# Spreading a finish phase over the attention before it and the local layers behind it

**Profile.** One profiled execution on the slowest core, in us unless ns is written; L12 is line 12 of the kernel. 1 busy time (PEld: TensorE's weight loads), 2 busy tenths in 40 slices (PEclk: granted clock), 3 DMA queues, 4 the chain that ended last, 5 costly groups with the idle time before them and its releaser, 6 DMA issues. The chain is left out here.

```text
span 1654.1 us, 30523 instructions
## 1 busy us (share of the span) xinstructions
PE 1431.1 (87%) x10974; PEld 604.1 (37%) x10974; DVE 1278.8 (77%) x1505; ACT 1122.8 (68%) x1957; POOL 569.4 (34%) x476
## 2 busy tenths in 40 slices
PE   6679999999899999985677998888898888899875
PEld 3212222222122222211244555555555555555542
DVE  4579999999899999934478777777877777877843
ACT  3518888888788888885455666665566665566643
POOL 3303000000000000001376665656656656556510
PEclk9859999999999999997799999999999999999996
DMA  3951111111111110004011010100100100101001
GB/s 102 283 178 33 33 34 34 33 34 33 35 34 33 34 33 14 15 20 108 13 31 23 21 27 21 27 21 21 27 21 21 27 21 20 27 21 27 21 7 45
DMA packets 47772, 66.70 MB, mean 40 GB/s; under 512 B 9828, under 2 KB 21262, under 8 KB 47502
## 3 DMA queue, kind: packets, MB, share of 16 engines
q1 hardware_dynamic: 47629, 64.78, 14.5%
HBM read 24.26 MB, written 23.07 MB: 29 GB/s over the span
## 5 line engine op out<-in xcount | busy, mean ns | idle before, releaser
L610 DVE TENSOR_REDUCE row_max<-ps_max 128x1 f32<-128x1024 f32 x512 | 603.3, 1220 | 37.8 <-PE ps_max L645 33.7
L582 ACT ACTIVATE probs<-ps_score 128x512 f32<-128x512 f32 x1024 | 528.7, 604 | 89.3 <-PE ps_score L672 89.1
L645 PE MATMUL ps_max<-k_stack,q_stack 48*128 48x512 bf16 x1024 | 351.7, 399 | 11.5 <-PEq L84 7.0
L672 PE MATMUL ps_score<-q_stack,k_stack 51*128 51x512 bf16 x1024 | 310.3, 386 | 35.7 <-ACT probs L582 24.6
L686 PE MATMUL ps_out<-probs,v_slots 128*16 128x512 f32 x2048 | 273.6, 601 | 0.0
L1531 POOL TENSOR_TENSOR turned<-unit,table 128x1024 f32<-128x1024 f32 x64 | 156.5, 2445 | 301.1 <-DVE unit L1396 301.1
L672 PEld LDWEIGHTS ps_score<-q_stack,k_stack 51*128 51x128 bf16 x1024 | 76.3, 94 | 364.0 <-ACT probs L582 320.1
L506 POOL TENSOR_TENSOR max_parts<-zeros,row_max 128x16 bf16<-128x16 f32 x32 | 7.3, 230 | 581.6 <-DVE row_max L610 581.6
L1535 POOL TENSOR_TENSOR turn_sin<-unit,table 128x512 f32<-128x512 f32 x128 | 175.0, 1388 | 0.0
L1539 POOL TENSOR_TENSOR turned<-turned,turn_sin 128x1024 f32<-128x1024 f32 x64 | 151.8, 2371 | 5.0
L1276 ACT ACTIVATE probs_t<-ps_turn 128x1024 f32<-128x1024 f32 x64 | 65.6, 1025 | 102.9 <-PE ps_turn L1112 102.7
(11 more groups left out here) (159 smaller groups left out, 2186.7 us busy)
## 6 DMA issues: line engine op xcount, KB each, us to landing
v_mix<-v_aug SPq DMA_DIRECT2D x128, 130.0 KB, 2.3
part_rows<-qk_parts SPq DMA_DIRECT2D x48, 256.0 KB, 6.2
head_rows<-head_out SPq DMA_DIRECT2D x32, 256.0 KB, 2.1
q_stack<-part_rows SPq DMA_DIRECT2D x32, 192.0 KB, 3.7
k_stack<-part_rows SPq DMA_DIRECT2D x32, 192.0 KB, 4.5
x_tok<-in_L_attn_x_dram SPq DMA_DIRECT2D x8, 256.0 KB, 3.2
q_stack<-max_rows SPq DMA_DIRECT2D x128, 3.0 KB
numer<-head_rows SPq DMA_DIRECT2D x4, 512.0 KB, 4.9
```

The lines of the kernel that those rows point to most:

```text
L582: nc.scalar.activation(probs[:, n % RING, h], ps_score[slot % BANKS][:, :], ACT.Exp, scale=ATT_SCALE).then_inc(bank_read, 1)
L610: nc.vector.tensor_reduce(row_max[:, c, q, h:h + 1], ps_max[k % 2][:, :, :].rearrange("p a k -> p (a k)"), AX.X, ALU.max).then_inc(max_tak ...
L645: mm = nc.tensor.matmul(ps_max[k % 2][:, half, :], t["q_stack"][rows, 2 * j + pair, q * P:(q + 1) * P], t["k_stack"][rows, 2 * j + pair, h ...
L672: nc.tensor.matmul(ps_score[slot % BANKS][:, :], t["k_stack"][rows, 2 * j + pair, k * P:(k + 1) * P], t["q_stack"][rows, 2 * j + pair, c * ...
```

**Old kernel.**

| before | value |
|---|---|
| time, median of 3 runs | 1653.35 us (1653.08 to 1655.29) |
| the profiled execution's own time | 1655.98 us |
| its span | 1654.1 us |
| busy over the span | TensorE 1431.1 us (87%), VectorE 1278.8 (77%), ScalarE 1122.8 (68%), GpSimd 569.4 (34%) |
| busy in 240 to 400 us (attention) | TensorE 153.88, VectorE 153.51, ScalarE 141.91 of 160 us |
| busy in 716 to 746 us (last group) | TensorE 24.07, VectorE 0.71, ScalarE 26.62 of 30 us |
| busy in 1000 to 1200 us (local layers) | TensorE 177.80, VectorE 154.94, ScalarE 124.00, GpSimd 124.59 of 200 us |

**Computes.**

```python
h = _layernorm(x, axis=-1) * (1 + ca) + sa               # x: (4, 1024, 128)
x = x + ga * attention(h)                                # 16 heads of 8, full softmax, output through Wo, bo
h = _layernorm(x, axis=-1) * (1 + cb) + sb
x = x + gb * ffn(h)

def _layer(x, wqkv, qs, ksc, wo, lg, lb, w1, b1, w2, b2):    # ffn: two of these layers
    h = shift_token(x)                                   # the upper 64 channels move on by one token
    q, k, v = split(h @ wqkv)                            # 8 heads of 64
    q, k = rotary_xpos(l2norm(q) * qs, l2norm(k) * ksc)
    x = x + local_attention(q, k, v) @ wo                # windows of 64: own and the one before
    h = shift_token(x)
    h = (h - mu) / jnp.sqrt(var + 1e-05) * lg + lb
    a, g = jnp.split(h @ w1 + b1, 2, axis=-1)
    return x + (a * gelu(g)) @ w2 + b2
```

**Modification.** The finish phase is taken out as a phase. For batches 0 to 2 its chunks are finished during the attention of the next batch: three extra uses of the score banks per chunk (projection, centring, variance), at blocks 10, 14 and 17 of a group, with a guess of the inverse at block 8, the remaining operations on ScalarE and GpSimd. The last batch's two chunks are finished in the first slots of the local layers, in the buffers of the norm and gate work. The Fori loops over the middle batches are written out. In the local layers the token shift goes from VectorE copies to DMAs on SyncE's queue, and norm_mid takes three VectorE operations instead of four, with intermediate values in PSUM and half the squared reciprocal root from ScalarE. The diff, cut:

```diff
...
+    FIN_AT = 8
+    FIN_STEPS = (10, 14, 17)
...
+        def finishing(g, n, i, steps=FIN_STEPS):
+
+            b, time = g // NG, BLOCKS * (g % NG) + n
+            for h in range(2):
+                for step, block in enumerate(steps):
+                    if b and not i and time == BLOCKS * h + block:
+                        return 2 * (b - 1) + h, step
+            return None
...
+            def load_rows(m):
+
+                b, h = divmod(m, 2)
+                sp.wait_ge(out_placed[h], OUT_INC * NG * (b + 1) + 1)
+                after(sp, f_context, m)
+                for k, dst in enumerate((f_num, f_den)):
+                    sp.dma_start(dst[:, :], rows[k, :, :, m * CH:(m + 1) * CH]).then_inc(f_loaded, 16)
...
                     if not final:
                         place_rows(g + 1, (j + 1) % NG, 0)
                     place_out(b, g, j, 0)
                     if not last:
...
             batch(0, first=True)
-            with sp.Fori(1, B - 1) as b:
+            for b in range(1, B - 1):
...
+            def invert(m):
+
+                pool.wait_ge(f_guessed, m + 1)
+                nc.gpsimd.tensor_tensor(f_step[:, :], f_den[:, :], f_inv[:, :], ALU.mult).then_inc(f_stepped, 1)
+                pool.wait_ge(f_stepped, 3 * m + 1)
+                nc.gpsimd.tensor_scalar(f_step[:, :], f_step[:, :], -2.0, None, ALU.add).then_inc(f_stepped, 1)
+                pool.wait_ge(f_stepped, 3 * m + 2)
+                nc.gpsimd.tensor_tensor(f_inv[:, :], f_step[:, :], f_inv[:, :], ALU.mult).then_inc(f_stepped, 1)
+                pool.wait_ge(f_stepped, 3 * m + 3)
+                if m:
+                    pool.wait_ge(bank_ready, done("finish", m - 1, 0))
+                nc.gpsimd.tensor_tensor(f_ctx[:, :], f_num[:, :], f_inv[:, :], ALU.mult).then_inc(f_context, 1)
+
...
+            def norm(m):
+
+                b, at = m // 2, 1 + m % 2 * CH
+                pool.wait_ge(f_rstd_ready, m + 1)
+                nc.gpsimd.tensor_tensor(f_step[:, :], f_c[:, :], f_rstd[:, :], ALU.mult).then_inc(f_normed, 1)
+                pool.wait_ge(f_normed, m + 1)
+                nc.gpsimd.tensor_scalar(t["xa"][:, b, at:at + CH], f_step[:, :], t["mod"][:, 4, b:b + 1],
...
                     g = NG * b + j
+                    finish = b > 0 and j < 2
+                    m = 2 * (b - 1) + j
+                    if finish:
+                        invert(m)
                     if not (last and j == NG - 1):
-                        for c in range(2):
-                            negative_parts(g + 1, c)
+                        negative_parts(g + 1, 0)
+                    if finish:
+                        add_gated(m)
+                        square(m)
+                        norm(m)
+                    if not (last and j == NG - 1):
...
+            def guess_inverse(m):
+
+                act.wait_ge(f_loaded, 32 * m + 32)
+                after(act, f_context, m)
+                nc.scalar.activation(f_inv[:, :], f_den[:, :], ACT.Ln).then_inc(f_logged, 1)
+                act.wait_ge(f_logged, m + 1)
+                nc.scalar.activation(f_inv[:, :], f_inv[:, :], ACT.Exp, scale=-1.0).then_inc(f_guessed, 1)
...
+            def finish(m, step):
+
+                b, bank = m // 2, bank_of("finish", m, step)
+                act.wait_ge(bank_ready, done("finish", m, step))
+                if step == 0:
+                    act.wait_ge(ga_ready, 1)
+                    after(act, f_added, m)
+                    nc.scalar.activation(f_gated[:, :], bank[:, :], ACT.Identity, scale=t["minus_ga"][:, b:b + 1],
+                                         bias=t["ga_bias"][:, b:b + 1]).then_inc(bank_read, 1)
+                elif step == 1:
+                    after(act, f_normed, m)
+                    nc.scalar.activation(f_c[:, :], bank[:, :], ACT.Copy).then_inc(bank_read, 1)
+                else:
+                    after(act, f_normed, m)
+                    nc.scalar.activation(f_rstd[:, :], bank[:, :], ACT.Ln, bias=t["eps_col"][:, :]
+                                         ).then_inc(bank_read, 1)
+                    act.wait_ge(bank_read, done("finish", m, step))
+                    nc.scalar.activation(f_rstd[:, :], f_rstd[:, :], ACT.Exp, scale=-0.5).then_inc(f_rstd_ready, 1)
...
+                            if turned(g, n, i):
+                                keep_rows(*turned(g, n, i))
+                            if finishing(g, n, i):
+                                finish(*finishing(g, n, i))
+                            act.wait_ge(bank_ready, done("score", g, n, i))
+                            nc.scalar.activation(probs[:, n % RING, h], bank_of("score", g, n, i)[:, :], ACT.Exp,
                                                  scale=ATT_SCALE).then_inc(bank_read, 1)
+                            if finishing(g, n, i, (FIN_AT,)):
+                                guess_inverse(finishing(g, n, i, (FIN_AT,))[0])
...
+            def free_bank(*use):
+
+                if place[use] >= BANKS:
+                    pe.wait_ge(bank_read, place[use] - BANKS + 1)
...
+            def finish(m, step):
+
+                free_bank("finish", m, step)
+                if step == 0:
+                    pe.wait_ge(f_context, m + 1)
+                    weights, moving = t["wo"], f_ctx[:, :]
+                elif step == 1:
+                    pe.wait_ge(f_added, m + 1)
+                    weights, moving = t["center"], t["x_t"][:, m * CH:(m + 1) * CH]
+                else:
+                    pe.wait_ge(f_squared, m + 1)
+                    weights, moving = t["mean"], f_sq[:, :]
+                nc.tensor.matmul(bank_of("finish", m, step)[:, :], weights[:, :], moving, start=True, stop=True
+                                 ).then_inc(bank_ready, 1)
...
-def finish_attention_phase(nc, t, dram):
...
+
+        LATE = range(NCH - 2, NCH)
...
+        def late(s, offset):
+
+            h, rest = divmod(s - offset, 3)
+            return h if rest == 0 and 0 <= h < len(LATE) else None
...
+            def shift(c):
+                l, b, par, at = place(c)
+                src = layer_buffers(l)[0]
+                if l:
+                    sp.wait_ge(x_out, c - (NCH - 1))
+                elif c in LATE:
+                    sp.wait_ge(fin_input, c - LATE[0] + 1)
+                after(sp, qk_done, TPC * (c - 1))
+                for lo in (0, 64):
+                    first = par * CH + (lo == 0)
+                    sp.dma_start(shifted[lo:lo + 64, c % 2, :], src[lo:lo + 64, b, first:first + CH]
+                                 ).then_inc(shift_ready[c % 2], 16)
...
+            def load_rows(h):
+                after(sp, fin_context, h)
+                for k, dst in enumerate((fin_num, fin_den)):
+                    sp.dma_start(dst, head_rows[k, :, :, LATE[h] * CH:(LATE[h] + 1) * CH]).then_inc(fin_loaded, 16)
+
+            sp.wait_ge(cleared, 6)
...
+            def finish_out(h):
+                pe.wait_ge(fin_context, h + 1)
+                after(pe, fin_var_logged, h)
+                nc.tensor.matmul(ps_mid[:, :], t["wo"][:, :], fin_ctx[:, :], start=True, stop=True
+                                 ).then_inc(fin_projected, 1)
...
+                if late(s, 3) is not None:
+                    finish_variance(late(s, 3))
...
+                if late(s, 1) is not None:
+                    finish_out(late(s, 1))
+                if late(s, 2) is not None:
+                    finish_centre(late(s, 2))
...
                 act.wait_ge(mid_logged, c + 1)
                 nc.scalar.activation(mid_sq[:, :], mid_sq[:, :], ACT.Exp, scale=-0.5).then_inc(mid_rstd_ready, 1)
+                act.wait_ge(mid_rstd_ready, c + 1)
+                nc.scalar.activation(mid_half[:, :], mid_sq[:, :], ACT.Square, scale=ROOT_HALF).then_inc(mid_half_ready, 1)
...
+            def finish_guess(h):
+                act.wait_ge(fin_loaded, 32 * h + 32)
+                nc.scalar.activation(fin_inv, fin_den, ACT.Ln).then_inc(fin_logged, 1)
+                act.wait_ge(fin_logged, h + 1)
+                nc.scalar.activation(fin_inv, fin_inv, ACT.Exp, scale=-1.0).then_inc(fin_guessed, 1)
...
+            def finish_gated(h):
+                b = LATE[h] // 2
+                act.wait_ge(fin_projected, h + 1)
+                nc.scalar.activation(fin_gated[:, :], ps_mid[:, :], ACT.Identity, scale=t["minus_ga"][:, b:b + 1],
+                                     bias=t["ga_bias"][:, b:b + 1]).then_inc(fin_gated_ready, 1)
...
+                if late(s, 0) is not None:
+                    finish_guess(late(s, 0))
+                if late(s, 1) is not None:
+                    finish_gated(late(s, 1))
+                if late(s, 2) is not None:
+                    finish_square(late(s, 2))
...
-            def shift(c):
-                l, b, par, at = place(c)
-                src = layer_buffers(l)[0]
-                if l:
-                    dve.wait_ge(x_out, c - (NCH - 1))
```

(96 more changed lines are left out.)

298 lines of the change are left out of this document (109 added, 189 removed).

**Estimate beforehand.** ScalarE's exponentials were taken to pace the attention, with VectorE's work and TensorE's wait for mid_h in the local layers. Sum: 1653.4 - 49.5 + 33 + 10 - 32 = 1615 us, between 1592 and 1636.

**After the run.** New time over old: 0.9915, so faster.

The changed kernel takes 1639.4 us (median; 1637.0 to 1644.0), the kernel before 1653.9 us in the same runs: a ratio of 0.9915, interval 0.9892 to 0.9938. It is faster by 14.5 us, where 38 were forecast, and lies above the range (1592 to 1636).

A forecast was written before the change was run, and what follows sets the result against it.

The forecast's parts named there:

- The border: Finish phase between the attention's last output copy and the local layers: removing it takes some 49.5 us off the path.
- The price in the attention: Finishing six chunks inside the attention: 5.5 us each, 33 in all, with ScalarE operations and a first-matmul wait.
- The fill of the local pipeline: Last batch's two chunks in the local layers' filling slots: about 10 us more, first shift by DMA included.
- The local layers: VectorE has some 5 us less per chunk there; 2 us of span gained per chunk, 32 us.
- the wait for mid_h: TensorE's wait in the local layers, 25.3 us in 16 chunks, was to shrink as VectorE has less work.
- The other side: Each finish step stalls score rotation by 4 us (18 steps, 72 us), local layers gain only 5: 1681 us; slower 0.05.

**Why the prediction was wrong.**

The direction was right, the size was not: 38 us were forecast, 14.5 were measured. The main cause is the price of finishing a chunk (512 tokens) inside the attention, 8.4 us where 5.5 were taken. Six chunks made 50.6 us instead of 33. Against that, 5.5 us were gained at loops that vanished, which the sum had left out, so the attention grew by 46.6 us instead of 33 (1.5 of it ahead of the first finished chunk, within what the runs differ by there): half of the error of 26.6 us between the forecast and the profiled spans.

- **The border.** That 49.5 us of finish phase would leave the path was right: 49.9.
- **The price in the attention, the step that failed.** The prediction said that a chunk costs some 4 us of ScalarE's time, and that its first matmul also waits for the GpSimd chain behind a guess of the inverse (two ScalarE operations) "taken two blocks earlier, which is a little too late"; a block is four exponentials. It took 5.5 us a chunk in all, which leaves 1.5 for this wait and all else. The mechanism was right, the size of the waits was not: they cost 4.7. TensorE waited 2.7 us a chunk, ScalarE stood idle for 3.3, and behind five of the six waits TensorE came back at its lower clock (0.50), for about 1.4 us more; the fall of the clock was not in the sum. With the three steps of a chunk (projection, centring, variance) put two, one and one blocks later, nothing else changed, the wait was 0.0 and a chunk cost 4.6 us: 3.8 less. With the guess one block later too, so that the load of the denominators had landed, a chunk cost 3.7, another 0.9 less, and close to the 3.97 us of ScalarE's six operations. That these set what is left agrees in size; of them only the guess was taken away alone (1.0 us for two operations of 0.63).
- **Luck.** With the later steps alone the kernel took 1613.8 us, almost the forecast of 1615. That is luck: in its trace the attention came out 10.7 us better than forecast, the fill 3.6 and the rest of the local layers 7.7 us worse.
- **What could have been worked out.** Two blocks are 4.74 us (four exponentials in 2.06 and 0.31 idle, twice). The chain is two ScalarE operations of 0.63 and four GpSimd operations of about 1.26: 6.3 us even with the load in time. A wait of 1.6 us could be read off the profile before, and that is about what was priced. Two things were left out: the load of the denominators, for which ScalarE waited 0.6 us a chunk, and the fall of the clock.
- **The loops.** Writing them out was left out of the sum. Alone it made the kernel before 1648.2 us against 1655.2; 5.5 us of that lie in the attention, most of them in the group in which the loop turns, 43.7 instead of 39.2.
- **The fill of the local pipeline** (from the first clearing to the fifth copy of turned probabilities). Ten microseconds were forecast, 14.8 measured. With the late finish left out the same stretch took 74.1 us instead of 87.6, so the last batch's two chunks cost 13.5 us; this term was mis-sized. Each of their round trips through matmul, square and copy stands in the engines' order in front of the tile work: with the variance matmul alone put behind a slot's projection, 3.1 us went away by the ninth copy. What the rest consists of was not measured.
- **The local layers.** Two microseconds per chunk were forecast, 32 for 16 chunks, and 2.2 measured in an undisturbed period (49.0 to 46.8); 1.3 of them came from the norm alone, 0.9 from the shift alone. But only 13 full periods lie behind the fill, and three of those were 48.5 because TensorE's clock fell: 13 x 2.2 less 3 x 1.7 is 23.5, and 23.4 us were measured. The reason that the prediction gave, the wait for mid_h, is only the norm's part, and there 9.6 of 20 us came back as a wait for q_t; the shift's copies made TensorE wait for f_probs.
- **The other side.** The prediction's strongest way to a slower kernel was that each of 18 steps stalls by 4 us. That did not happen: only the first of a chunk's three steps had a wait of that kind, of 2.7 us.

**What to carry to other kernels.**

When work moves from a phase of its own into the gaps of another, count for every step that is put into an in-order queue whether its input is there: sum the producing chain, load included, and lay it against the time between the two places. Here the first step two blocks later, and the two behind it one block later, cost nothing and gave 25.6 us (1639.4 to 1613.8); the same work a little early stopped everything that stood behind it for 2.7 us a chunk, and behind five of the six waits TensorE's clock was at 0.50. Price a gain per period by the periods that really run undisturbed (13 of 16 chunks here, less three with the clock down), and price loops that vanish as well (5.5 us here).

**What the runs showed of the hardware that was not expected.**

- A GpSimd power of 128x512 float32 values took 82 us, where a product of the same shape took 1.26.
- A VectorE reciprocal of 128x512 took 3.34 us, of 128x8 about 0.2. The negated product of 128x512 behind it took 0.89 us in the first late chunk and 2.02 in the second.
- A turn of the loop left TensorE 3.23 us without an instruction in the middle of the attention; what it waited for in that time the profile does not show.
- The norm's VectorE operation on two SBUF inputs (128x512 float32) took 2.01 us while GpSimd worked and 0.69 us while it was idle, in the same kernel; the one ahead of it, with one input in PSUM, took 0.69 either way.
- With the local layers' chunk period at 46.8 us, TensorE's clock fell to the lower level (0.50) in two to four periods of an execution, at 1.7 us each (48.5 against 46.8); with the period at 47.7 and 48.1 it fell in none. At 47.7 TensorE's longest wait, 1.85 us for q_t, is the same as at 46.8. Why it takes some periods and not others stays open.
